# Scatters given out anew over the stages, a second FFN without turned hidden rows, and picks collected inside the last graph layer

## The diff under test

- The scatters per block, before and after: softmax 36 and 80 weight scatters; weighted sum 148 and 148; gate of the first FFN 16 and 14; its route 16 weight scatters, now 20 count scatters; its experts 26 weight and 97 count scatters, now 56 count scatters, up to two behind each tile that is put back; weighted product 205 in one go, now 206 in step with the products; sums of the second graph layer 34 and 34; gate of the second FFN 12 and 14; its route 26 and 34; its experts 42 and 52.
- In the second FFN the first layer's product is made turned: the expert's weights, which VectorE copies to a fixed place (`staged`), are the stationary operand, and the turned rows move. Four matmuls of 512 columns per pair of tiles become 16 of 128 columns, the turning of the hidden rows and its copy are gone, and the bias is one value per row, spread over the nodes.
- The block that adds the picks is gone. The `Front` loads the picks in seven chunks of tiles, adds them and takes the statistics chunk by chunk. Only the first three tiles are ready before the products with the counts begin; the others are turned and multiplied between those products, in bank 7.

```diff
-PLACED = (20, 138, 174, 210, 358, 374, 390)
-COUNTED = (97, 302, 336, 348, 374)
+PLACED = (20, 138, 174, 254, 402, 416)
+COUNTED = (20, 76, 282, 316, 330, 364)
...
-        route(nc, g, "sw_route", logits, 1, CAP, SLOTS, r, g.xn, table, lambda pool: place_weights(nc, g, pool, PLACED[5], PLACED[6]))
+        route(nc, g, "sw_route", logits, 1, CAP, SLOTS, r, g.xn, table, lambda pool: place_counts(nc, g, pool, 0, COUNTED[0]))
...
-                first_of = lambda e: COUNTED[0] * e // E
-                left_of = lambda e: PLACED[6] + (ET - PLACED[6]) * min(e, 2) // 2
+                sent_by = lambda n: COUNTED[0] + (COUNTED[1] - COUNTED[0]) * min(n, (E - 1) * NR) // ((E - 1) * NR)
...
-                    place_weights(nc, g, pool, left_of(e), left_of(e + 1))
-                    place_counts(nc, g, pool, first_of(e), first_of(e + 1))
                     for n in range(NR):
                         pool.wait_ge(guarded, NR * e + n + 1)
                         put_rows(nc, r, y[:, e % 2, n, :], e * NR + n).then_inc(stored[e % 2], 16)
+                        place_counts(nc, g, pool, sent_by(NR * e + n), sent_by(NR * e + n + 1))
...
-                    if COUNTED[4] <= COUNTED[4] + t - 4 < ET:
-                        place_counts(nc, g, pool, COUNTED[4] + t - 4, COUNTED[4] + t - 3)
+                    if 4 <= t < 4 + ET - COUNTED[5]:
+                        place_counts(nc, g, pool, COUNTED[5] + t - 4, COUNTED[5] + t - 3)
...
-                        pe.wait_ge(xt_ready, t + 3)
-                        pe.wait_ge(biased, t + 1)
-                        for c in range(2):
-                            last = nc.tensor.matmul(g.ps[2 + s][:, :], xt[:, s, c * P:(c + 1) * P], w1[:, c, ds(e * H2, H2)],
-                                                    start=(c == 0), stop=(c == 1))
+                        pe.wait_ge(xt_ready, t + 1)
+                        pe.wait_ge(w1_staged, t + 1)
+                        if t >= 2:
+                            pe.wait_ge(biased, t - 1)
+                        for f in range(NC):
+                            for c in range(2):
+                                last = nc.tensor.matmul(g.ps[2 + s][:, f * P:(f + 1) * P], staged[:, s, c, f * P:(f + 1) * P], xt[:, s, c * P:(c + 1) * P],
+                                                        start=(c == 0), stop=(c == 1))
                         last.then_inc(hidden, 1)
...
-                def turn_hidden(i):
-                    for s in range(2):
-                        t = 2 * i + s
-                        pe.wait_ge(active, t + 1)
-                        pe.wait_ge(ht_ready, t + 1)
-                        for c in range(NC):
-                            last = nc.tensor.transpose(g.ps[4 + s][:, c * P:(c + 1) * P], h[:, s, c * P:(c + 1) * P], g.ident[:, :])
-                        last.then_inc(turned_h, 1)
...
-                        pe.wait_ge(ht_ready, t + 3)
+                        pe.wait_ge(active, t + 1)
...
                 turn_rows(0)
+                first_layer(0)
+                turn_rows(1)
                 pe.wait_ge(ready, 16 * len(held))
-                first_layer(0)
                 for i in range(0, PAIRS - 1):
-                    turn_rows(i + 1)
-                    turn_hidden(i)
                     first_layer(i + 1)
+                    if i + 2 < PAIRS:
+                        turn_rows(i + 2)
                     second_layer(i)
-                turn_hidden(PAIRS - 1)
                 second_layer(PAIRS - 1)
...
+                for i in range(0, PAIRS):
+                    if i + 1 < PAIRS:
+                        lift_rows(i + 1)
                     for s in range(2):
                         t = 2 * i + s
-                        act.wait_ge(biased, t + 3)
-                        nc.scalar.activation(h[:, s, :], h[:, s, :], ACT.Gelu).then_inc(active, 1)
+                        act.wait_ge(biased, t + 1)
+                        if t >= 2:
+                            act.wait_ge(product, t + 1)
+                        nc.scalar.activation(ht[:, s, :], h[:, s, :], ACT.Gelu).then_inc(active, 1)
...
+                def stage_w1(i):
+                    nc.vector.reg_load(own, r.expert[0:1, ds(2 * i, 2)])
+                    for s in range(2):
+                        t = 2 * i + s
+                        e = nc.vector.snap(own[s], min_val=0, max_val=E - 1)
+                        if t >= 2:
+                            dve.wait_ge(hidden, t - 1)
+                        nc.vector.tensor_copy(staged[:, s, :, :], w1[:, :, ds(e * H2, H2)]).then_inc(w1_staged, 1)
...
-                        nc.vector.tensor_copy(ht[:, s, :], g.ps[4 + s][:, :]).then_inc(ht_ready, 1)
+                        dve.wait_ge(hidden, t + 1)
+                        if t >= 2:
+                            dve.wait_ge(active, t - 1)
+                        nc.vector.tensor_tensor(h[:, s, :].rearrange("p (f n) -> p f n", f=NC), g.ps[2 + s][:, :].rearrange("p (f n) -> p f n", f=NC),
+                                                b1[:, ds(e * NC, NC)].unsqueeze(2).to_broadcast([P, NC, P]), ALU.add).then_inc(biased, 1)
...
                 for i in range(1, PAIRS):
                     add_bias(i)
+                    if i + 1 < PAIRS:
+                        stage_w1(i + 1)
                     finish(i - 1)
-                    copy_hidden(i)
                 finish(PAIRS - 1)
-
-        collect_rows(nc, g, "mo", r, 2, [g.acc, g.acct[:, :, :].rearrange("p c n -> p (c n)").rearrange("p (t d) -> p t d", d=D)])
...
-            place_counts(nc, g, pool, COUNTED[0], COUNTED[1])
+            place_counts_beside(nc, g, pool, COUNTED[1], COUNTED[2], used, 4, len(order) - 6)
...
+        self.cuts = (0, 3, 6, 10, 13, 17, 21, ST)
+        self.chunks = list(zip(self.cuts, self.cuts[1:]))
+        self.held_in = [sem(f"held_in{c}") for c in range(len(self.chunks))]
+        self.turn_at = {2 * (t - self.cuts[1]): t for t in range(self.cuts[1], ST)}
...
+    def load_held(self, sp, c):
+        lo, hi = self.chunks[c]
+        for j in range(2):
+            sp.dma_start(self.held(j, lo, hi), self.g.picked[j * ROWS + lo * P:j * ROWS + hi * P, :].rearrange("(t p) d -> p t d", p=P)).then_inc(self.held_in[c], 16)
...
+        self.load_held(sp, 0)
         for dst, src in ((k.w1[:, :, :], rows_in(a.l3g_w1)), (k.w2[:, :], a.l3g_w2), (k.b1[:, :], across(a.l3g_b1)), (k.b2[:, :], a.l3g_b2.to_broadcast([P, D]))):
             sp.dma_start(dst, src).then_inc(self.loaded, 16)
+        self.load_held(sp, 1)
+
+    def sync_between(self, sp, s):
+        if s + 2 < len(self.chunks):
+            self.load_held(sp, s + 2)
...
+    def turn(self, pe, t):
+        nc, g = self.nc, self.g
+        pe.wait_ge(self.collected, t + 1)
+        if t >= self.cuts[1]:
+            pe.wait_ge(self.evicted, t)
+        for c in range(2):
+            last = nc.tensor.transpose(self.raw(t)[:, c * P:(c + 1) * P], g.x[:, t, c * P:(c + 1) * P], g.ident[:, :])
+        last.then_inc(self.turned, 1)
+
+    def raw(self, t):
+        return self.g.ps[1 + t if t < self.cuts[1] else 7][:, 0:D]
+
+    def projected(self, t):
+        return self.g.ps[4 + t if t < self.cuts[1] else 7][:, D:D + C3]
+
+    def multiply(self, pe, t):
+        pe.wait_ge(self.lhs_ready, t + 1)
+        for c in range(2):
+            last = self.nc.tensor.matmul(self.projected(t), self.lhs[:, t % 4, c * P:(c + 1) * P], self.k.w1[:, c, :], start=(c == 0), stop=(c == 1))
+        last.then_inc(self.product, 1)
+
...
+        for t in range(self.cuts[1]):
+            self.turn(pe, t)
+        pe.wait_ge(self.centred, 2)
+        for t in range(self.cuts[1]):
+            self.multiply(pe, t)
+
+    def between(self, pe, s, k):
+        q = 3 * s + k
+        if q - 1 in self.turn_at:
+            self.multiply(pe, self.turn_at[q - 1])
+        if q in self.turn_at:
+            self.turn(pe, self.turn_at[q])
...
+        nc, g, k = self.nc, self.g, self.k
+        nc.scalar.activation(k.dinv[:, :], g.deg[:, :], ACT.Sqrt, bias=g.ones[:, 0:1]).then_inc(self.rooted, 1)
+        for c, (lo, hi) in enumerate(self.chunks):
             act.wait_ge(self.aggr, hi)
             nc.scalar.activation(g.rstd[:, lo:hi], g.mv[:, lo:hi, 1], ACT.Sqrt, bias=g.eps[:, 0:1]).then_inc(self.root, 1)
-
-        def take(t):
-            act.wait_ge(self.turned, t + 1)
-            if t >= 4:
-                act.wait_ge(self.product, t - 3)
-            nc.scalar.activation(self.lhs[:, t % 4, :], g.ps[t % 2][:, 0:D], ACT.Copy).then_inc(self.lhs_ready, 1)
-
-        def high(c):
-            act.wait_ge(self.evicted, 5 * c + 5)
-            cut_high(nc, self.k.parts, self.k.hs, *self.chunks[c]).then_inc(self.high, 1)
-
-        def middle(c):
+            for t in range(lo, hi):
+                act.wait_ge(self.turned, t + 1)
+                if t >= 4:
+                    act.wait_ge(self.product, t - 3)
```

(152 more changed lines are left out.)

50 lines of the change are left out of this document (17 added, 33 removed).

## The computation

```python
# layer 1, graph: attention over the edges
ex = exp(alpha - segment_max(alpha, dst)[dst])
attn = ex / maximum(segment_sum(ex, dst)[dst], 1e-10)
out = segment_sum(h_src * attn[..., None], dst) + bias
# layer 1, FFN: 8 experts, one per node, capacity 489
# layer 2, graph
h = x @ weight_l
out = segment_sum(edge_val[:, None] * h[col], row) + bias_l + x @ weight_r + bias_r
# layer 2, FFN: 8 experts, two per node
h = gelu(xn @ W1[e] + b1[e]);  y_e = h @ W2[e] + b2[e];  y = sum of w[e] * y_e
# layer 3, graph: x -> gcn(relu(gcn(x, W1, b1)), W2, b2)
# gcn: dinv[s] * dinv[d] * (x @ W)[s], summed by d, + b
```

## Baseline

| | |
|---|---|
| median of 3 runs | 3557.76 us (3557.14 to 3558.35) |
| profiled execution | 3557.47 us, span 3555.7 us |
| TensorE (PE) busy | 2950.1 us, 83% |
| VectorE (DVE) busy | 2029.2 us, 57% |
| ScalarE (ACT) busy | 1154.0 us, 32% |
| GpSimd (POOL) busy | 2010.0 us, 57% |
| weight scatters, 416 | 460.8 us, 1108 ns each |
| count scatters, 416 | 409.0 us, 983 ns each |
| products with the counts (L3273), 1027 records | 211.3 us |
| TensorE, softmax of the edges, 1421 to 1547 us | 29.36 us busy, mean granted clock 0.58 |
| TensorE, experts of the second FFN, 2611 to 2855 us | 236.81 us busy, mean granted clock 0.98 |

### One profiled run, no edit

The page is one execution under the profiler, slowest core; times in us unless marked ns, Lnnn a source line. Parts: engine busy times, 40 slices in busy tenths (PEclk is TensorE's granted clock), DMA queues, the critical chain, the costliest instruction groups (busy, mean ns, idle before and its releaser), DMA issues. The chain is left out here.

```text
span 3555.7 us, 48160 instructions
## 1 busy us (share of the span) xinstructions
PE 2950.1 (83%) x14638; PEld 2110.9 (59%) x14661; DVE 2029.2 (57%) x4826; ACT 1154.0 (32%) x2521; POOL 2010.0 (57%) x2030
## 2 busy tenths in 40 slices
PE   4888887995999999259995995998769949889696
PEld 3666665884555555159973663554547634447585
DVE  7666666964888888899983444000454460224422
ACT  4555552331222222259972221000223320103210
POOL 5777774876777777775556772776566612000042
PEclk9999999997999999679997997999879979999898
DMA  6555554002899988646643326552412145434254
GB/s 195 184 179 187 186 182 132 21 1 90 256 264 264 266 258 259 262 126 199 194 138 123 121 86 207 152 153 73 162 50 64 60 137 193 161 109 159 80 179 133
DMA packets 288588, 555.13 MB, mean 156 GB/s; under 512 B 62353, under 2 KB 184661, under 8 KB 287702
## 3 DMA queue, kind: packets, MB, share of 16 engines
q1 hardware_dynamic: 207046, 396.42, 33.8%
q0 software_dynamic: 81296, 155.63, 15.9%
HBM read 377.18 MB, written 174.69 MB: 155 GB/s over the span
## 5 line engine op out<-in xcount | busy, mean ns | idle before, releaser
L161 POOL DMA_INDIRECT edge_weights<-shares,share_cell x416 | 460.8, 1108 | 219.8 <-PE bank L1574 111.7
L152 POOL DMA_INDIRECT edge_counts<-repeats,count_cell x416 | 409.0, 983 | 149.5 <-issue 115.3
L534 POOL DMA_INDIRECT layer_gnn_sum_rows<-xn_rows,src_cols x416 | 416.6, 1002 | 126.6 <-issue 114.4
L1248 POOL DMA_INDIRECT layer_gnn_s_rows<-gat_rows,src_cols x416 | 403.3, 970 | 145.3 <-issue 114.9
L1296 PE MATMUL bank<-layer_gnn_h_nodes,layer_gnn_s_onehot_t 128*128 x1664 | 483.4, 414 | 1.0 <-DVE layer_gnn_s_onehot_t L1317 0.2
L598 PE MATMUL bank<-layer_gnn_sum_onehot,layer_gnn_sum_rows 128*128 128x256 f32 x832 | 275.5, 415 | 84.5 <-DMA layer_gnn_sum_rows<-xn_rows,src_cols 71.2
L1296 PEld LDWEIGHTS bank<-layer_gnn_h_nodes,layer_gnn_s_onehot_t 128*128 128x128 f32 x1664 | 283.4, 190 | 79.0 <-issue 3.9
L1306 ACT ACTIVATE layer_gnn_s_enc<-bank 128x256 f32<-128x256 f32 x416 | 159.4, 383 | 414.3 <-PE bank L1289 407.6
L2860 PE MATMUL bank<-layer_gnn_b_weights,xn_nodes 128*128 128x391 f32 x768 | 255.7, 495 | 37.4 <-DMA layer_gnn_b_weights<-edge_weights 37.4
L1573 PE MATMUL bank<-layer_gnn_w_onehot,layer_gnn_w_part 128*128 128x256 f32 x832 | 251.0, 384 | 12.8 <-DVE layer_gnn_w_part L1618 12.2
L735 DVE TENSOR_TENSOR edge_sums_turned<-edge_sums_turned,bank 128x512 f32 x208 | 143.0, 687 | 161.0 <-PE bank L599 158.3
(11 more groups left out here) (645 smaller groups left out, 5919.2 us busy)
## 6 DMA issues: line engine op xcount, KB each, us to landing
kept_rows<-layer_gnn_s_rows SPq DMA_DIRECT2D x104, 512.0 KB, 4.3
layer_gnn_w_rows<-kept_rows SPq DMA_DIRECT2D x104, 512.0 KB, 4.3
edge_weights<-layer_gnn_sum_zeros SPq DMA_DIRECT2D x108, 400.0 KB
layer_gnn_b_weights<-edge_weights SPq DMA_DIRECT2D x54, 782.0 KB, 4.5
layer_gnn_gcn_sum_counts<-edge_counts SPq DMA_DIRECT2D x50, 836.0 KB
layer_gnn_s_dst_across<-in_dst_row SPq DMA_DIRECT2D x104, 256.0 KB
edge_counts<-layer_gnn_no_edges SPq DMA_DIRECT2D x25, 836.0 KB, 8.4
layer_ffn_e_w<-in_l1f_w SPq DMA_DIRECT2D x16, 1024.0 KB
```

The lines of the kernel that those rows point to most:

```text
L152: nc.gpsimd.indirect_dma_start(g.counts, bass.IndirectOffsetOnAxis(ap=g.cell[:, sent(t):sent(t) + 1].bitcast(U32), axis=0), g.repeats[:, s ...
L161: nc.gpsimd.indirect_dma_start(g.weights, bass.IndirectOffsetOnAxis(ap=g.share_cell[:, sent(t):sent(t) + 1].bitcast(U32), axis=0), g.share ...
L534: nc.gpsimd.indirect_dma_start(rows[:, t % U, :], None, table, bass.IndirectOffsetOnAxis(ap=g.srcc[:, t:t + 1].bitcast(U32), axis=0)).then ...
L1248: nc.gpsimd.indirect_dma_start(rows[:, t % U, :], None, htable, bass.IndirectOffsetOnAxis(ap=g.srcc[:, t:t + 1].bitcast(U32), axis=0)).the ...
```

## Measured

The edit cost 0.98% of the run time.

| | before | after |
|---|---|---|
| median (range, runs) | 3558.05 us (3556.97 to 3559.94, 6) | 3594.82 us (3586.57 to 3596.56, 6) |
| profiled execution | 3557.47 us, span 3555.7 us | 3591.56 us, span 3589.8 us |
| mean granted TensorE clock | 0.924 | 0.918 |

The ratio after/before is 1.0098, 95% interval 1.0085 to 1.0111: slower by 36.8 us. The forecast was 3568, range 3542 to 3593, so the side was right and the size too small: 3594.82 lies 1.8 us above the range's upper end, within the spread of the six runs.

What follows compares the result with a forecast made beforehand. The prediction took each block between barriers to end with its slowest engine. Its terms, +46 softmax, +14 routes, -5 and -19 experts, -25 front, summed to +11 us: 3568 us, range 3542 to 3593.

Steps and rivals of the forecast that it cites:

- Softmax: Softmax of the edges: of 44 added scatters eight or nine fit, the other 35 or so run after everything else, +46 us.
- Routes: Routes of the first and second FFN: 4 and 8 scatters more, together about +14 us.
- Experts of the first FFN: First FFN's experts: fewer scatters free GpSimd, but TensorE is full there, so only -5 us.
- the pacing: Weighted product: its scatters given in step with the products were priced at nothing.
- Experts of the second FFN: Second FFN's experts, taken as bound by TensorE: -19 us, since GpSimd has three operations in 44 of 56 tiles.
- The dropped transposes: Second FFN's experts: eight transposes of a pair, 1.04 us with the tail, dropped 28 times, -25 us.
- VectorE's copy of the weights: Second FFN's experts: this copy may hold up GpSimd, one reason for taking -19 us instead of -25.
- Collecting and the front: Last graph layer: products start about 49 us earlier, 14 us of work and some 10 of waits return, -25 us net.
- The other side: Whole kernel: products without waits, experts' whole 25 us, routes hiding part of their scatters, about 3543 us; faster given 0.27.

## Review

### Why the forecast of "slower" held, and why it was 27 us short

**The main cause, shown.** The change put 44 more scatters into the softmax of the edges, a block that had room for about eight. Where they ran alone, GpSimd issued one scatter of 128 values per 1.26 us (0.96 busy, 0.30 idle). Every other engine was through at 1548.4 us, the next block began at 1600.8, and in those 52.4 us VectorE and TensorE were busy for 0.00 us. With the 44 scatters put among the first FFN's experts instead, and nothing else undone, the kernel took 3547.43 us against 3594.82: 47.4 us less, more than the whole loss of 36.8 (the kernel before took 3559.88 us beside it, 3558.05 beside the changed one). The softmax fell from 161.7 to 109.6 us and those experts grew from 264.0 to 269.2 us.

**Softmax: mechanism right, size 6 us short.** The prediction counted 35 scatters that run alone, 46 us. It took the block to end with the last scatter. In the changed kernel the next block began 6.9 us after that scatter's end, and that is the size that was missing. A tail was there to be read in the trace before, behind the last scatter of the weighted product: 2473.81 + 0.96 to 2482.88, 8.1 us.

**Routes: right.** Twelve more scatters in the two routing blocks were priced at 14 us; measured 5.1 + 9.5 = 14.6 us.

**The gate of the second FFN: left out of the sum.** It got two scatters more and grew by 3.4 us. With the old counts it was back at 28.3 us; four kernels with the new ones took 30.7 to 31.8. Two scatters at 1.26 us are 2.5 us of it, the rest stays open. The gate of the first FFN, with two fewer, did not change (28.4 us).

**Experts of the first FFN: right.** Forecast −5 us for 67 fewer scatters, measured −7.0. The reason given was that TensorE is full there; it was busy for 225.6 of 271.0 us, 83%. The block took 264.0 us with 56 scatters, 265.3 with 92, 269.2 with 100 and 271.0 with 123.

**The weighted product: the step that failed.** The change no longer issues this block's 206 scatters in one go but in step with TensorE's products. The prediction gave "nothing to the pacing", as if that block ended with its products. It ends with its scatters. Before the change TensorE finished about 2467.7 and GpSimd's last scatter started at 2473.81. Tied to the products, the scatters waited 19.1 us in 36 places and the last one came at 2533.38, 15.5 us after TensorE's end. With the pacing alone taken out, the block took 305.95 us instead of 315.2 and the kernel 3584.97 us instead of 3594.82. The rows that say which engine ends this block stood in the trace before; the prediction put the term at nothing without them.

**Experts of the second FFN: the number right, the reason for its size mostly not.** The dropped transposes were put at 25 us, and −19 was taken because GpSimd now has three operations in 44 of 56 tiles. Measured −17.9. But GpSimd accounts for little of the missing part: with the old counts of scatters, 42 instead of 52 in this block, the experts took 223.3 us against 224.6, and ended with their additions, not with GpSimd. More of it is TensorE's own: its busy time fell by 21.0 us (236.81 to 215.85), not 25. The transposes' rows summed to 29.2 us, while those of the first layer's products grew from 104.8 to 106.3 us and those of the second layer's from 101.4 to 102.7. So −19 came out close in part by luck. The other reason given, that VectorE's copy of the weights would hold up GpSimd, hardly showed: GpSimd's operations there averaged 1.00 us (161.80 us, 161 of them) against 0.97 before (150.11 us, 154).

**Collecting and the front: right, 4 us too hopeful.** An earlier start of 49 us was forecast and 46.6 measured; 24 us of work and waits were to come back in the products and 25.2 did. Net −21.4 us, forecast −25. With the old counts of scatters the start came 50.8 us earlier and 28.9 came back in the products, net −21.9. So the new counts delayed the start by 4.2 us, and the products were 3.7 us shorter, at a mean granted clock of 0.99 against 0.96.

**The sum.** The span grew by 34.1 us, 23 more than the forecast +11. The parts: softmax 6.0, pacing 8.5, start of the front and waits 3.6, gate 3.4, all ahead of the softmax 1.5 (the change has nothing there), experts of the second FFN 1.1, routes 0.6, the rest 0.4, less 2.0 for the first FFN's experts. The other side, 3543 us, needed the routes to hide scatters; they hid 0.6 us of the 15.2 that twelve scatters take. The bundle was two changes of opposite sign: with every scatter given out as before, the new FFN and front alone took 3518.52 us, ratio 0.9888, a gain of 41.4 us. Giving the scatters out anew cost 76.3 us (3594.82 less 3518.52; two comparisons, in which the kernel before took 3558.05 and 3559.88 us).

### What to carry to other kernels

In this kernel, side work moved onto one engine cost little only up to the end of the block's other engines, and even eight scatters that fitted made the softmax 3.7 us longer. So count, block by block, how many fit between that engine's last operation and the barrier. The same 44 scatters cost 52 us in a block with room for eight and 5 us in one where TensorE was busy for 225.6 of 271.0 us. Before tying an engine's work to another's progress, look which of the two ends the block: pacing the engine that ended last made this block 9.3 us longer. When a change bundles parts, price each; here a gain of 41 us was hidden under a loss of 76.

### What the runs showed of the hardware, not expected

**A tail behind the last scatter.** Between the end of a block's last scatter and the start of the next block no engine shows work, and the time differs by block: 8.1 to 8.2 us at the end of the weighted product, in all six kernels, 6.9 in the softmax with 80 scatters, 3.9 in the softmax with 44, and 3.75 at the end of the second route. The data of the last scatters doesn't fill it: the DMA engines moved nothing between 1595.0 and 1600.5 us in the softmax with 80 scatters, between 1545.5 and 1548.5 in the one with 44, and between 2476 and 2482 at the end of the weighted product before the change. What fills it stays open.

**Long scatters beside scans.** The kernel before, timeline early in its softmax:

```profile
1447.18 0.96 POOL L161 DMA_INDIRECT edge_weights<-shares,share_cell  x1 [0.30 <-issue]
1447.59 7.09 DVE L1484 TENSOR_TENSOR_SCAN layer_gnn_fwd<-edge_sums_turned,layer_gnn_score_t 128x3328 f32<-128x3328 f32 x1
1448.44 7.00 POOL L161 DMA_INDIRECT edge_weights<-shares,share_cell  x1 [0.30 <-issue]
1454.60 7.07 DVE L1486 TENSOR_TENSOR_SCAN layer_gnn_bwd<-edge_sums_turned,layer_gnn_score_t 128x3328 f32<-128x3328 f32 x1
1455.75 6.67 POOL L161 DMA_INDIRECT edge_weights<-shares,share_cell  x1 [0.30 <-issue]
1462.73 0.96 POOL L161 DMA_INDIRECT edge_weights<-shares,share_cell  x1 [0.30 <-issue]
```

A scatter issued during a scan of two operands ends 0.76 and 0.75 us after the scan (1455.44 against 1454.68, 1462.42 against 1461.67). The same holds for all seven scans of the block, with 0.75 to 0.77 us. So the block's 36 scatters took 82.4 us, 2.29 each, and the room for more was smaller than its length of 110 us suggests. The Trainium skill, page "SBUF — State Buffer", section "SBUF: two separate sides", says that VectorE and GpSimd share a port pair under an exclusive lock, held for a whole instruction, which VectorE takes in a two-port performance mode or, against a GpSimd operation that reads SBUF, with two SBUF inputs; and that GpSimd cannot write descriptors while a two-port operation holds it. The trace agrees in that a scatter waits for the whole scan. Where the section puts its end at about 115 ns behind the VectorE operation, 0.75 to 0.77 us were measured here. The number of operands alone doesn't decide: beside a reciprocal with one operand (3.35 us from 1537.30 on in the run with 44 scatters in the softmax) the scatter at 1538.52 took 0.96 us, but beside two TENSOR_SCALAR with one (2.01 us each, from 1508.43 and 1510.36 on in the kernel before) the scatters took 2.10 and 2.33 us.

**The price of a scatter.** The Trainium skill, page "DMA: Bandwidth & Descriptors", calls descriptor generation "small, variable" in its section on the path through GpSimd. No run shows how much of a scatter's time on GpSimd is that, but the whole was neither small nor variable here: the scatters that ran alone held GpSimd for 0.95 to 0.96 us each, at a pitch of 1.26 us, and 37 of them made the 52.4 us in which no other engine worked.
